# Moving the early projections and squares of a transformer block out of the score ring into an idle PSUM bank

### Which function is being tuned?

```python
norm = maximum(linalg.norm(x, axis=-1, keepdims=True) * x.shape[-1] ** (-0.5), EPS)
h = x / norm * norm_w
return h * scale[:, None, :] + shift[:, None, :]          # _adaln
...
p = softmax(attn)                                          # scores of 16 heads, 256 x 256, masked
out = einsum('bhnm,bhmd->bhnd', p, v).transpose(0, 2, 1, 3).reshape(B, N, C)
return out @ proj_w.T + proj_b                             # _attention
...
x = x + _attention(_adaln(x, c, ...), attention_mask, qkv_w, proj_w, proj_b)
x = x + _mlp(_adaln(x, c, ...), mlp_w1, mlp_b1, mlp_w2, mlp_b2)
```

### Which lines change?

For chunks 0 and 1 the projection leaves the score ring. o_num and the projection's weights are split by GpSimd into two fp32r parts each (the kernel before split neither), and the product is formed as hi x hi in one step, and lo x hi plus hi x lo in the next, in bank 6 while no batch's P times V uses it. The residual is taken on VectorE one step after that. The squares' two products, before in one step, take two steps, in bank 7, and the square and its split stand in two places of GpSimd's program. The mean comes six steps later, and its logarithm, the inverse, the norm and the shift come seven steps later; the projection begins two steps later. Two of GpSimd's six splits of the MLP's weights come one step of four later, and the second chunk's h2 is split after the loop. Chunks 2 and 3 are unchanged. The ring has two items fewer.

```diff
 
 
 P_LN_SUM, P_INVERSE_SUM, P_OVER_SUM, P_PROJECT, P_SQUARE, P_MEAN, P_LN_NORM, P_INVERSE_NORM, P_NORM, P_SHIFT, \
-    P_SECOND_PART = (7, 8, 9, 11, 12, 15, 15, 16, 18, 20, 23)
+    P_SECOND_PART = (7, 8, 9, 13, 16, 21, 22, 23, 25, 27, 30)
 RING = 3
 RING_TURNS = 2
 LAG = 2
...
     AT_SHIFT, AT_SECOND_PART = (3, 3, 5, 5, 6, 7, 7, 8, 8, 9, 9)
 OUT_LAG = 3
 EARLY = NC - 2
-K_OVER_SUM, K_SQUARE, K_PARTS_H2 = (3, 4, 6)
-W_STEPS = (4, 5, 6, 7, 9, 10)
+K_OVER_SUM, K_SQUARE, K_PARTS_H2 = (3, 5, 8)
+W_STEPS = (4, 5, 6, 7, 10, 11)
+K_PROJ_W = 3
 P_PROJECT_LATE, P_MEAN_LATE, P_LN_LATE = (10, 12, 13)
 SPLIT_PAIRS = NC * MLP // C - 2
 GB = OUT_LAG + 1
...
         if p < UNITS:
             items += [("scores", p, 0), ("scores", p, 1)]
         items += [("turn", k) for k in range(RING_TURNS) if turn_position(k) == p]
-        items += [("project", c) for c in range(NC - 1) if project_position(c) == p]
+        items += [("project", c) for c in range(EARLY, NC - 1) if project_position(c) == p]
         items += [("square", c) for c in range(EARLY, NC - 1) if square_position(c) == p]
     return items
 
...
     return 6 + k // 2 % 2
 
 
+def project_bank(c):
+
+    return 6 + BC * (c + 1) % 2
+
+
 def square_bank(c):
 
-    return 6 + (BC * (c + 1)) % 2
+    return 6 + (BC * (c + 1) + 1) % 2
 
 
 def build(nc, x_t, small, mask, front_w, back_w, out_t):
...
         h2_hi = sb("h2_hi", [C, G // 2, CH], F32R)
         h2_lo = sb("h2_lo", [C, G // 2, CH], F32R)
         w_parts = sb("w_parts", [C, 6, CH], F32R)
+        o_hi, o_lo = h2_hi, h2_lo
+        proj_hi, proj_lo = (h2_lo[:, NC - 1, i * C:(i + 1) * C] for i in range(2))
 
         with ExitStack() as stacks:
             k_stack = stacks.enter_context(nc.sbuf_tensor("k_stack", [C, STACKS, G, CH], BF16))
...
         s_proj = sem("s_proj")
         s_sq2 = sem("s_sq2")
         s_sq2_early = sem("s_sq2_early")
+        s_on_hi = sem("s_on_hi")
+        s_on_lo = sem("s_on_lo")
+        s_proj_w = sem("s_proj_w")
+        s_proj_early = sem("s_proj_early")
+        s_y_early = sem("s_y_early")
         s_sq2_hi = sem("s_sq2_hi")
         s_sq2_lo = sem("s_sq2_lo")
         s_ss2 = sem("s_ss2")
...
             def over_sum(c):
                 pool.wait_ge(s_rec, 2 * c + 2)
                 nc.gpsimd.tensor_tensor(o_num[:, c, :], o_num[:, c, :], o_den[:, c, :], ALU.mult).then_inc(s_on, 1)
+                pool.wait_ge(s_on, c + 1)
+                nc.gpsimd.tensor_copy(o_hi[:, c, :], o_num[:, c, :]).then_inc(s_on_hi, 1)
+
+            def second_part_o(c):
+                pool.wait_ge(s_on_hi, c + 1)
+                nc.gpsimd.tensor_tensor(o_lo[:, c, :], o_num[:, c, :], o_hi[:, c, :].bitcast(F32),
+                                        ALU.subtract).then_inc(s_on_lo, 1)
+
+            def proj_parts():
+                pool.wait_ge(s_wb, 16)
+                nc.gpsimd.tensor_copy(proj_hi, proj_w).then_inc(s_proj_w, 1)
+                pool.wait_ge(s_proj_w, 1)
+                nc.gpsimd.tensor_tensor(proj_lo, proj_w, proj_hi.bitcast(F32), ALU.subtract).then_inc(s_proj_w, 1)
 
             def square_2(c):
-                pool.wait_ge(s_ad, drained(item("project", c)))
+                pool.wait_ge(s_y_early, c + 1)
                 if c >= 1:
                     pool.wait_ge(s_squares, c)
                 nc.gpsimd.tensor_tensor(sq2_early, y[:, c, :], y[:, c, :], ALU.mult).then_inc(s_sq2_early, 1)
+
+            def parts_sq2(c):
                 pool.wait_ge(s_sq2_early, c + 1)
                 nc.gpsimd.tensor_copy(h2_hi[:, c, :], sq2_early).then_inc(s_sq2_hi, 1)
                 pool.wait_ge(s_sq2_hi, c + 1)
...
                                         ALU.subtract).then_inc(s_mp, 1)
 
                 for c in range(EARLY):
+                    if k == 4 * (c + 1) + K_OVER_SUM + 1:
+                        second_part_o(c)
                     if k == 4 * (c + 1) + K_SQUARE:
                         square_2(c)
+                if k == K_PROJ_W:
+                    proj_parts()
                 if k in W_STEPS:
                     w_part(W_STEPS.index(k))
 
...
                 for c in range(EARLY):
                     if k == 4 * (c + 1) + K_OVER_SUM:
                         over_sum(c)
+                    if k == 4 * (c + 1) + K_SQUARE:
+                        parts_sq2(c)
                     if k == 4 * (c + 1) + K_PARTS_H2:
                         parts_h2(c)
 
+            parts_h2(EARLY - 1)
 
             for n in range(SPLIT_PAIRS):
                 pool.wait_ge(s_gated_hi, n + 1)
...
                         pe.wait_ge(s_turned, k - RING_TURNS)
                     for c in range(EARLY):
                         if k == 4 * (c + 1) + 5:
+                            pe.wait_ge(s_y_early, c + 1)
+                        if k == 4 * (c + 1) + 7:
                             pe.wait_ge(s_inv2, 2 * c + 1)
                 pe.wait_ge(s_mp, 2 * (k + 1))
                 for t in range(KT):
...
                                              ident[:, :])
                 mm.then_inc(done, 1)
 
+            def project_early(c, term):
+                projected = bank[:, project_bank(c), :]
+                if term == 0:
+                    pe.wait_ge(s_turned, 4 * (c + 1) + 4 - RING_TURNS + 1)
+                    pe.wait_ge(s_proj_w, 2)
+                    pe.wait_ge(s_on_hi, c + 1)
+                    nc.tensor.matmul(projected, proj_hi, o_hi[:, c, :], start=True, stop=False)
+                if term == 1:
+                    nc.tensor.matmul(projected, proj_lo, o_hi[:, c, :], start=False, stop=False)
+                    pe.wait_ge(s_on_lo, c + 1)
+                    nc.tensor.matmul(projected, proj_hi, o_lo[:, c, :], start=False, stop=True).then_inc(s_proj_early, 1)
+
+            def mean_square_early(c, term):
+                squares = bank[:, square_bank(c), :]
+                if term == 0:
+                    pe.wait_ge(s_turned, 4 * (c + 1) + 6 - RING_TURNS + 1)
+                    pe.wait_ge(s_sq2_hi, c + 1)
+                    nc.tensor.matmul(squares, mean_w[:, :].bitcast(F32R), h2_hi[:, c, :], start=True, stop=False)
+                if term == 1:
+                    pe.wait_ge(s_sq2_lo, c + 1)
+                    nc.tensor.matmul(squares, mean_w[:, :].bitcast(F32R), h2_lo[:, c, :], start=False,
+                                     stop=True).then_inc(s_squares, 1)
+
             def project(c):
                 projected = ring_bank(item("project", c))
-                if c == 0:
-                    pe.wait_ge(s_wb, 16)
                 pe.wait_ge(s_on, c + 1)
                 nc.tensor.matmul(projected, proj_w, o_num[:, c, :], start=True, stop=True).then_inc(s_a, 1)
 
             def mean_square_2(c):
-                if c < EARLY:
-                    squares, done = bank[:, square_bank(c), :], s_squares
-                    pe.wait_ge(s_turned, 4 * (c + 1) + 4 - RING_TURNS + 1)
-                else:
-                    squares, done = ring_bank(item("square", c)), s_a
-                if c < EARLY:
-                    pe.wait_ge(s_sq2_hi, c + 1)
-                    nc.tensor.matmul(squares, mean_w[:, :].bitcast(F32R), h2_hi[:, c, :], start=True, stop=False)
-                    pe.wait_ge(s_sq2_lo, c + 1)
-                    nc.tensor.matmul(squares, mean_w[:, :].bitcast(F32R), h2_lo[:, c, :], start=False, stop=True).then_inc(done, 1)
-                    return
+                squares, done = ring_bank(item("square", c)), s_a
                 pe.wait_ge(s_sq2, c - EARLY + 1)
                 nc.tensor.matmul(squares, mean_w[:, :], sq2[:, c % 2, :], start=True, stop=True).then_inc(done, 1)
 
...
                     p_times_v((u - LAG) // 2, (u - LAG) % 2)
                 if p % 4 == 0 and 4 <= p <= UNITS:
                     turn_maxima(p // 4 - 1)
-                for c in range(NC - 1):
+                for c in range(EARLY):
+                    for term in range(2):
+                        if p == project_position(c) + term:
+                            project_early(c, term)
+                        if p == square_position(c) + term:
+                            mean_square_early(c, term)
+                for c in range(EARLY, NC - 1):
                     if p == project_position(c):
                         project(c)
                     if p == square_position(c):
...
                     behind = p - LEAD - BC * G * (c + 1)
                     if c >= EARLY and behind == P_OVER_SUM:
                         over_sum(c)
-                    if p == project_position(c):
+                    if c < EARLY and p == project_position(c) + 2:
+                        dve.wait_ge(s_proj_early, c + 1)
+                        residual(c, project_bank(c), s_y_early)
+                    if c >= EARLY and p == project_position(c):
                         n = item("project", c)
                         dve.wait_ge(s_a, n + 1)
                         residual(c, n % RING, s_ad)
```

### Where does the old version spend its time?

One profiled execution on the slowest core, in us unless ns is written; L12 is line 12 of the kernel. 1 busy time (PEld: TensorE's weight loads), 2 busy tenths in 40 slices (PEclk: granted clock), 3 DMA queues, 4 the chain that ended last, 5 costly groups with the idle time before them and its releaser, 6 DMA issues.

```text
span 168.8 us, 3694 instructions
## 1 busy us (share of the span) xinstructions
PE 148.4 (88%) x1312; PEld 75.2 (45%) x1312; DVE 141.1 (84%) x236; ACT 134.1 (79%) x249; POOL 87.0 (52%) x139
## 2 busy tenths in 40 slices
PE   7878777969999999899979899887989999998992
PEld 7654234413444344334323234332226866785870
DVE  8876999886899999988998898984554999959992
ACT  8489866974899899978999969999778764797740
POOL 8439957391557442947365573363000565426660
PEclk9999999975999999999999999999999999999999
DMA  4857551647102374512021030130220300010103
GB/s 94 259 201 218 147 165 39 180 138 212 40 4 70 94 220 110 148 68 64 6 82 46 6 102 26 31 101 4 67 59 0 115 14 2 0 62 0 62 4 124
DMA packets 15336, 14.28 MB, mean 85 GB/s; under 512 B 2718, under 2 KB 14422, under 8 KB 15318
## 3 DMA queue, kind: packets, MB, share of 16 engines
q1 hardware_dynamic: 13910, 13.12, 25.7%
q0 software_dynamic: 1408, 0.93, 2.1%
HBM read 4.34 MB, written 3.15 MB: 44 GB/s over the span
## 4 chain that ended last, share of the span: by engine, by line
PE 39%; DVE 26%; ACT 15%; issue 12%; POOL 6%; DVEq 0%; POOLq 0%; ACTq 0%
DVE neg_max L1182 16%; PE bank L739 12%; ACT p_exp L1033 9%; PE bank L646 7%; POOL gated_lo L549 6%; PE bank L718 5%; PE bank L677 2%; PE bank L789 2%; PE bank L593 1%; DVE k_stack L1092 1%; PE bank L790 1%; PE bank L791 1%; DVE xn L1308 1%; ACT h L897 1%; ACT o_den L882 1%
## 5 line engine op out<-in xcount | busy, mean ns | idle before, releaser
L1182 DVE TENSOR_REDUCE neg_max<-bank 128x2 f32<-128x512 f32 x128 | 81.4, 686 | 8.3 <-PE bank L646 6.6
L1033 ACT ACTIVATE p_exp<-bank 128x512 f32<-128x512 f32 x128 | 69.3, 596 | 11.8 <-PE bank L718 10.5
L739 PE MATMUL bank<-p_exp,v_all 128*25 128x256 f32 x512 | 41.6, 399 | 0.7
L549 POOL TENSOR_TENSOR gated_lo<-rs,gated_hi 128x512 fp32r<-128x512 f32 x14 | 18.4, 1312 | 26.4 <-ACT gated_hi L1062 25.0
L646 PE MATMUL bank<-k_stack,q_stack 62*128 62x256 bf16 x256 | 25.8, 278 | 6.6 <-DVE neg_max L1182 4.3
L718 PE MATMUL bank<-q_stack,k_stack 64*128 64x256 bf16 x256 | 25.6, 276 | 5.3 <-ACT p_exp L1033 5.3
L526 POOL DMA_DIRECT2D q_stack<-max_rows x32 | 17.7, 555 | 18.2 <-ACT max_rows L982 13.5
L646 PEld LDWEIGHTS bank<-k_stack,q_stack 62*128 62x128 bf16 x256 | 8.4, 94 | 31.8 <-DVE neg_max L1182 26.5
L718 PEld LDWEIGHTS bank<-q_stack,k_stack 64*128 64x128 bf16 x256 | 11.4, 97 | 14.0 <-ACT p_exp L1033 8.9
L739 PEld LDWEIGHTS bank<-p_exp,v_all 128*25 128x25 f32 x512 | 9.5, 103 | 16.7 <-issue 8.4
L510 POOL CAST max_parts<-neg_max 128x16 bf16<-128x16 f32 x16 | 3.1, 196 | 21.8 <-DVE neg_max L1182 21.8
(11 more groups left out here) (122 smaller groups left out, 221.0 us busy)
## 6 DMA issues: line engine op xcount, KB each, us to landing
q_stack<-parts SPq DMA_DIRECT2D x18, 128.0 KB
k_stack<-parts SPq DMA_DIRECT2D x18, 128.0 KB
o_rows<-o_sb SPq DMA_DIRECT2D x8, 256.0 KB, 2.1
o_den<-o_rows SPq DMA_DIRECT2D x8, 128.0 KB, 3.2
o_num<-o_rows SPq DMA_DIRECT2D x8, 128.0 KB, 3.0
out_t<-o_num SPq DMA_DIRECT2D x8, 128.0 KB, 1.9
back<-back_w SPq DMA_DIRECT2D x1, 832.0 KB, 8.5
x_sb<-x_t SPq DMA_DIRECT2D x3, 256.0 KB, 5.3
```

What stands on the lines that cost most here:

```text
L549: nc.gpsimd.tensor_tensor(gated_lo[:, n % GB, :], gated[:, n % GB, :], gated_hi[:, n % GB, :].bitcast(F32), ALU.subtract).then_inc(s_gated ...
L739: mm = nc.tensor.matmul(bank[32 * j:32 * j + V_WINDOW, 6 + b % 2, half * N:(half + 1) * N], v_all[:, b, t, :, :].rearrange("p h w -> p (h ...
L1033: nc.scalar.activation(p_exp[:, u % 4, par, :, :], bank[:, RING + v % RING, :].rearrange("p (t q) -> p t q", t=KT), ACT.Exp, scale=D ** -0 ...
L1182: nc.vector.tensor_reduce(out=neg_max[:, k % 2, :, par, g], in_=bank[:, n % RING, :].rearrange("p (t k) -> p t k", t=KT), axis=AX.X, op=AL ...
```

### How long did it take before?

| what | value |
|---|---|
| time, median of 3 runs | 170.63 us (169.99 to 171.02) |
| time of the profiled execution | 170.57 us |
| its span | 168.8 us |
| PE busy | 148.4 us (88%) |
| DVE (VectorE) busy | 141.1 us (84%) |
| ACT (ScalarE) busy | 134.1 us (79%) |
| POOL (GpSimd) busy | 87.0 us (52%) |
| chain that ended last | PE 39%, DVE 26%, ACT 15%, issue 12%, POOL 6% |

### What was expected?

VectorE, PE and ScalarE run close together in attention, so extra work costs time where it falls unless another engine is late in that step. Terms 1.0 - 0.3 - 0.9 = -0.2 us gave 170.4 us, range 169.1 to 171.7.

### Faster or slower?

Run time went up by 0.95%.

The changed kernel took 172.10 us, median of 11 runs (171.07 to 174.08), against 170.60 us of the kernel before (11 runs, 168.86 to 171.56): ratio 1.0095, 95% interval 1.0065 to 1.0124, slower by about 1.6 us. That lies above the range of the prediction.

The account below looks back on a forecast made before the run.

Parts of the forecast that it names:

- projection +1.0: Early chunks' projection moved out of the ring as three fp32r products: about 0.5 us worse per chunk, 1.0 us for both.
- squares -0.3: Spreading the squares' products in the attention steps: gives back 0.15 us per chunk, 0.3 us in all.
- norm and shift -0.9: Second chunk's norm (0.68 us) and shift (1.08 us) leave the full steps for the last ones: 0.9 us credited.
- GpSimd's added work: On GpSimd in the attention stage: gains 1.9 us per chunk, which its idle time holds.
- The strongest way to slower: ScalarE's logarithms, inverses, drain and shift pile up in seven steps, nothing hidden behind the projection: end at 171.8 us.

### Why was the prediction wrong?

The prediction was 170.4 us, from a sum of -0.2 us over the stretch in which the moved work lies (projection +1.0, squares -0.3, norm and shift -0.9). The kernel took 172.1 us against 170.6 us before. (A step below is one of the 72 of the attention, counted by its query-by-key scores from 0, 1.25 us long where nothing disturbs it; four steps, a period, share one transfer of maxima. The first projection stands in steps 37 and 38.)

**The main cause lies outside that stretch.** The change also has GpSimd split the projection's weights early, between 45 and 46 us, and with that split in that place a transfer of maxima lands 1.9 us late. This is the step that failed: the prediction put GpSimd's added work at nothing because its idle time holds it, counted only the 1.9 us per chunk of splitting the attention output, and had no term for the weights' split. The idle time did hold nearly all of that work; what cost was a transfer of maxima, which depends on where that work stands. In both traces of the changed kernel TensorE waits 1.6 us in step 24 for the transfer of the maxima, which took 4.4 us from issue to landing instead of 2.5 us, though it was issued at the usual time. One 16 KB packet of instructions, 0.92 us of a DMA engine, lies among its packets, and the last two of its 64 go after that packet. With the same split three periods later, and nothing else changed, the median was 170.6 us; with it one period later, 170.7 us (in a set of runs where the kernel before took 171.2 us); with it where the change puts it, 172.1 and 172.3 us in two sets of runs. That one constant is worth most of the loss: 1.7 us between the medians of one set of runs (172.26 and 170.59 us), 1.2 us by the ratios to the kernel before (1.0095 and 1.0026). With the split later those ratios were 1.0026 and 1.0018, neither measurably above 1. The loss is not the clock's: among runs whose granted clock averaged 0.976 to 0.98, the seven of the changed kernel have a median of 172.2 us, and the six with the split three periods later 170.6 us.

**How far that is shown.** That the place of the weights' split makes most of the loss is shown by the runs that change it alone. That it does so through the instruction packet is read from traces, and no run moved the packet and nothing else. Eight traces were taken, two of the changed kernel and one each of the kernel before and of five variants. At step 24 the packet was inside the transfer twice (both of the changed kernel, step 24 of 2.96 and 3.02 us) and ahead of it six times (step 24 of 1.37 to 1.67 us). In the two, no packet of any queue starts for 0.7 us while the instruction packet is under way; after it other packets go first, for 0.2 us in one trace and 0.8 us in the other, and then the last two of the transfer. A stretch at half clock between 36 and 45 us stands in one of the two and in three of the six, so it does not tell them apart.

The same happens eight steps earlier, at less cost. The transfer for step 16 had an instruction packet inside in five of the eight traces: it landed after 3.0 to 3.2 us at the latest, TensorE waited 0.4 to 0.7 us, and step 16 took 1.81 to 2.07 us. With the packet ahead, in three, these were 1.8 to 2.9 us, 0 to 0.3 us, and 1.36 to 1.68 us. The changed kernel stood on both sides there: in its first trace TensorE waited, and in its second, with the clock at half speed from 38 to 45 us, it did not:

```profile
...
45.19 0.39 PE L766 MATMUL bank<-q_stack,k_stack 64*128 64x256 bf16 x4 [0.44 <-DMA q_stack<-max_rows]
...
```

So whether a packet meets a transfer can differ between two executions of one kernel. The weights' split alone, added to the kernel before, left the packet ahead of the transfer for step 24 and the time the same (171.3 against 171.2 us). So GpSimd's 0.8 us of work is not by itself the cause; the loss goes with where the instruction packet falls, which the split's place sets together with the rest of the program. Which engine's instructions the packet holds, and why it falls there, stays open.

The Trainium skill ("Runtime: NRT & Kernel Launch", Instruction fetch mechanics) says that instructions are refilled in 16 KiB blocks over a DMA queue, at a cost that is mostly hidden. The size agrees with the trace (a packet of 16 KB); at step 24 the cost was hidden in six traces, and in two a transfer on the chain came 1.9 us later with such a block in it.

The Trainium skill's "DMA: Bandwidth & Descriptors" (Queues, rings and completion order) says that a DMA engine switches between its queues only at packet boundaries, and (Why a DMA increments its semaphore by 16 and not by 1) that a transfer of GpSimd has landed only when all sixteen engines have counted. By these rules one engine busy for 0.92 us holds up the whole transfer. The traces agree as far as they go: 62 of 64 packets had gone, two came after the block, in one of the two traces after 0.8 us of another queue's packets as well.

**A smaller part.** Step 20 took 1.88 and 1.70 us in the changed kernel's traces against 1.45 us before, as the transpose waited for GpSimd's split maxima. It took 1.95 us with the weights' split alone added, and 1.54 to 1.60 us with the split later. So 0.2 to 0.4 us of these two traces is GpSimd's time itself; the median with the weights' split alone did not show it (171.3 against 171.2 us).

**The forecast sum.** From step 33 to the end the traces read 100.4 us before and 100.4 us after: -0.1 against the forecast -0.2. That it came out so is luck, by errors that cancel: it gained 0.85 us in the steps of the first early chunk, lost 0.23 us in the second's and 0.56 us at the end.

- Projection, forecast +1.0 us for two chunks. This held roughly for the first chunk; in the second other moved work falls into the same steps. Around the first projection (steps 34 to 40) the steps that it loaded before, 34 to 36, took 1.71, 2.16 and 1.60 us, 1.72 us more than three undisturbed ones; in the changed kernel the seven from 34 to 40 take 10.84 us, 2.09 us more than undisturbed, so +0.4 us a chunk against +0.5 forecast. VectorE sits idle 0.25 and 0.48 us, and the residual, though nothing waits ahead of it, still lengthens its step to 1.85 us. The changed kernel's timeline:

```profile
...
75.70 0.50 PE L715 MATMUL bank<-h_hi,h_lo 128*128 128x512 f32 x1
...
76.57 1.29 DVE L1236 TENSOR_REDUCE neg_max<-bank 128x2 f32<-128x512 f32 x2 [0.25 <-PE bank L681]
...
77.25 0.50 PE L717 MATMUL bank<-h_hi,h_lo 128*128 128x512 f32 x1
...
77.58 0.40 PE L719 MATMUL bank<-h_lo 128*128 128x512 f32 x1
...
78.33 1.29 DVE L1236 TENSOR_REDUCE neg_max<-bank 128x2 f32<-128x512 f32 x2 [0.48 <-PE bank L681]
...
79.54 0.74 DVE L1264 SCALAR_TENSOR_TENSOR rest<-bank,small_sb,x_sb 128x512 f32<-128x512 f32 x1
...
```

- Squares, forecast -0.3 us. I had put the 0.57 us in which VectorE sat idle in step 39 down to the squares' two products on PE. They were only one of two causes in the same place. With the squares and the norm moved and the projection left in its place, steps 39 and 40 took 3.07 us instead of 3.11, since a transfer of maxima was late there: GpSimd squared and split (2.9 us) ahead of issuing it. The changed kernel has GpSimd issue it between the square and its split, and this wait of 0.57 us is gone; the products cost 0.57 us again in steps 45 and 46, where they now stand.

- Norm and shift out of the full steps, forecast -0.9 us for the second chunk and nothing for the first. The work left its steps and came back later. With the norm later and the projection left alone, the first early chunk's steps gained 0.6 us, but the second's took 0.5 us more and the end 0.6 us more. In the last steps of the changed kernel the inverse for the norm (L936) and the next chunk's logarithm (L932) stand next to each other on ScalarE, and PE waits for the exponentials behind them:

```profile
...
115.09 0.65 ACT L936 ACTIVATE parts<-parts 128x512 f32<-128x512 f32 x1
...
115.61 0.65 ACT L932 ACTIVATE o_den<-o_den 128x512 f32<-128x512 f32 x1
...
116.80 0.39 PE L766 MATMUL bank<-q_stack,k_stack 64*128 64x256 bf16 x4 [0.69 <-ACT p_exp L1087]
...
```

The strongest way to slower that the prediction named, ScalarE's work piled up with nothing hidden behind the projection, gave nearly the right time (171.8 us) for a reason that the runs do not bear out: the kernel with only the later squares and norm measured the same as before (171.0 us, ratio 1.0010, interval to 1.0049).

### What carries over to other kernels?

Price every instruction that a change adds, also far from the place it is about: here two short ones 25 us ahead of the rest decided the result. Where a small transfer stands in the chain with nothing to spare (TensorE waited 0.25 us for this one in the kernel before too), look at its time from issue to landing and at all queues, the instruction queue too, and try the added work one or two periods later before judging the change. When an engine idles beside a heavy instruction, read what the other engines wait for in that same step; the late one may be a transfer that was issued behind unrelated work.

### What did the runs show of the hardware?

Instruction packets of 16 KB came every 8 to 15 us in the attention steps of these traces, each taking 0.9 to 1.5 us, among the packets of data. At step 24, with one inside a transfer of 64 small packets, that transfer landed after 4.4 us, and with it ahead after 2.3 to 3.0 us. With one pair of GpSimd instructions three periods later the packet lay ahead of that transfer instead of inside it, and the median fell from 172.26 to 170.59 us with the same work done.
